# Expert stage of a vision tower: exponentials before the feature split, one similarity product a block earlier, other work behind each spread unit

### What does this kernel compute?

```python
sim = einsum(q, keys)                    # two halves of 64 keys each
sx, ix = top_k(sim[0], 8); sy, iy = top_k(sim[1], 8)
scores, pk = top_k(sx[..., :, None] + sy[..., None, :], 8)     # 8 of 64 pairs
indices = take_along_axis(ix * 64 + iy, pk)                    # 8 of 4096 experts
h = gelu(einsum(x, down_embed[indices]))
out = einsum(softmax(scores) * h, up_embed[indices])
```

### What was edited?

GpSimd computes the exponentials of the next even tile directly behind the product remainders, ahead of the feature split, and those of the odd tile behind the split. It leaves out the first of the eight scores of each head, whose difference to itself is zero: `exps` is set to 1.0 once, and 56 of 64 elements are computed per tile. TensorE forms the similarities of the first tile of a block (r = 0) at the end of the block two before it, not amid `up` of the block before, and ScalarE's copies follow. Behind each unit of the second spread TensorE runs three matmuls of `down` where it ran six; behind each unit of the first spread three of `up` where it ran six. ScalarE does the first gelus later.

```diff
@@ -448,6 +448,7 @@
             link(pool.memset(ident[:, :], 0.0))
             pool.affine_select(out=ident[:, :], in_=ident[:, :], compare_op=ALU.not_equal, fill=1.0,
                                base=0, pattern=[[-1, P]], channel_multiplier=1).then_inc(s_const, 1)
+            pool.memset(exps[:, :], 1.0)
             pool.memset(row_exp[:, :], float(np.exp(1.0))).then_inc(s_const, 1)
             pool.memset(neg_half[:, :], -0.5).then_inc(s_const, 1)
             pool.iota(iota8[:, :], pattern=[[1, TOPK]], base=0, channel_multiplier=0,
@@ -512,10 +513,14 @@
 
             def exps_step(T):
                 pool.wait_ge(s_ex, T + 1)
-                pool.tensor_tensor(exps_in[:, :].rearrange("p (h k) -> p h k", h=HEADS), score[:, :, :],
-                                   score[:, :, 0:1].to_broadcast([P, HEADS, TOPK]), ALU.subtract).then_inc(s_em, 1)
+                later = score[:, :, 1:TOPK]
+                e_in = exps_in[:, :].rearrange("p (h k) -> p h k", h=HEADS)[:, :, 1:TOPK]
+                pool.tensor_tensor(e_in, later, score[:, :, 0:1].to_broadcast([P, HEADS, TOPK - 1]),
+                                   ALU.subtract).then_inc(s_em, 1)
                 pool.wait_ge(s_em, T + 1)
-                pool.tensor_tensor(exps[:, :], row_exp[:, :], exps_in[:, :], ALU.pow).then_inc(s_e, 1)
+                pool.tensor_tensor(exps[:, :].rearrange("p (h k) -> p h k", h=HEADS)[:, :, 1:TOPK],
+                                   row_exp[:, 0:HEADS * (TOPK - 1)].rearrange("p (h k) -> p h k", h=HEADS), e_in,
+                                   ALU.pow).then_inc(s_e, 1)
 
             def split_features(i, parts, par):
 
@@ -532,27 +537,21 @@
                                        ring[:, ch % RING, :].rearrange("p (b t) -> p b t", t=16),
                                        act_parts[:, par, :, at:at + 16, 0], ALU.subtract).then_inc(s_lo, 1)
 
-            def block_rests(i, par, last=False):
+            def block_rests(i, par):
                 product_rests(i, par, 0)
                 product_rests(i, par, 1)
-                if not last:
+                exps_step(2 * i + 2)
+                if i + 2 < NBLK:
                     split_features(i + 2, feat_parts[par], par)
+                exps_step(2 * i + 3)
 
             split_features(1, feat_parts[1], 1)
             exps_step(0)
             exps_step(1)
-            block_rests(0, 0)
-            exps_step(2)
-            exps_step(3)
-            for i in range(1, NBLK - 2, 2):
-                for n in range(2):
-                    block_rests(i + n, 1 - n)
-                    exps_step(2 * (i + n) + 2)
-                    exps_step(2 * (i + n) + 3)
-            block_rests(NBLK - 2, 1, last=True)
-            exps_step(TILES - 2)
-            exps_step(TILES - 1)
-            block_rests(NBLK - 1, 0, last=True)
+            for i in range(NBLK - 1):
+                block_rests(i, i % 2)
+            product_rests(NBLK - 1, 0, 0)
+            product_rests(NBLK - 1, 0, 1)
 
 
         @block.scalar
@@ -687,23 +686,23 @@
             copy_sims(3, True)
             split_features(feat_parts[0], 0, 32)
             copy_turned(2)
+            copy_sims(4, True)
 
             def full_block(i, par, loads):
                 other = 1 - par
                 product_parts(i, par, 0, 0, 4)
                 copy_turned(2 * i + 1)
                 product_parts(i, par, 0, 4, 8)
-                copy_sims(2 * i + 2, True)
-                product_parts(i, par, 1, 0, 4)
+                product_parts(i, par, 1, 0, 8)
                 gelus(i + 1, other, 0, 1)
-                product_parts(i, par, 1, 4, 8)
-                gelus(i + 1, other, 1, 2)
                 copy_sims(2 * i + 3, True)
                 if loads is not None:
                     split_features(feat_parts[par], par, loads)
-                gelus(i + 1, other, 2, GATE)
+                gelus(i + 1, other, 1, GATE)
                 copy_turned(2 * i + 2)
                 gelus(i + 1, other, GATE, BQ)
+                if i + 2 < NBLK:
+                    copy_sims(2 * i + 4, True)
 
             for i in range(1, NBLK - 2, 2):
                 for n in range(2):
@@ -828,22 +827,23 @@
                                                        skip_group_check=True)
                         ins.then_inc(s_mom, 1)
 
-            def down_half(i, parts, q, b):
-
-                if b == 0:
+            def down_piece(i, parts, q, first, end):
+
+                if first == 0:
                     pe.wait_ge(s_a, 16 * i + q + 1)
-                for n, (w, x, c) in enumerate(PART_PRODUCTS):
+                for k in range(first, end):
+                    b, n = divmod(k, len(PART_PRODUCTS))
+                    w, x, c = PART_PRODUCTS[n]
                     ins = nc.tensor.matmul(ps[:, q % 2, b * GT:(b + 1) * GT],
                                            down_parts[:, 2 * q + b, w, c * EA:(c + 1) * EA],
                                            parts[:, x, c * GT:(c + 1) * GT],
                                            start=(n == 0), stop=(n == len(PART_PRODUCTS) - 1))
-                if b == 1:
+                if end == 2 * len(PART_PRODUCTS):
                     ins.then_inc(s_d, 1)
 
             def down(i, parts, first, end):
                 for q in range(first, end):
-                    for b in range(2):
-                        down_half(i, parts, q, b)
+                    down_piece(i, parts, q, 0, 2 * len(PART_PRODUCTS))
 
             pe.sem_inc(s_a, 2)
             pe.wait_ge(s_rowf, (HALVES * ROW_USES + 1) * BT)
@@ -900,7 +900,9 @@
 
             def sim(i, par, r, n):
 
-                turns = max(2 * i + r - (0 if r == 0 else 1), 0) if i else 0
+                turns = 2 * i - 1 if i > 1 and r == 0 else 2 * i
+                if r == 0 and n == 0 and i:
+                    pe.wait_ge(s_fsplit, i + 1)
 
                 bank6_free(turns, 2 * (2 * i + r) + n)
                 nc.tensor.matmul(ps[:, 6, :], part_ones[:, :], bias_parts[:, n * 512:(n + 1) * 512],
@@ -978,42 +980,43 @@
             for n in range(2):
                 sim(1, 1, 1, n)
             turn_picks(1, 0, 8)
-
-            def first_spread(i, other):
+            for n in range(2):
+                sim(2, 0, 0, n)
+
+            def first_spread(i, other, sim_halves):
 
                 for u in range(4):
                     spread(i, 0, u)
-                    up(i - 1, other, 1, 2 * u, 2 * u + 2)
+                    up(i - 1, other, 1, u, u + 1)
                     if u == 1:
-                        turn_picks(i, 1, 4 * i + 4)
+                        turn_picks(i, 1, sim_halves)
 
             def full_block(i, par):
 
                 other = 1 - par
-                first_spread(i, other)
-                up(i - 1, other, 1, 8, 16)
-                sim(i + 1, other, 0, 0)
-                up(i - 1, other, 1, 16, EB)
-                sim(i + 1, other, 0, 1)
-                pe.wait_ge(s_fsplit, i + 2)
+                first_spread(i, other, 4 * i + 6)
+                up(i - 1, other, 1, 4, EB)
                 for u in range(4):
                     spread(i, 1, u)
-                    down_half(i + 1, feat_parts[other], u // 2, u % 2)
+                    down_piece(i + 1, feat_parts[other], 0, 3 * u, 3 * u + 3)
                 up(i, par, 0, 0, 16)
                 sim(i + 1, other, 1, 0)
                 up(i, par, 0, 16, EB)
                 sim(i + 1, other, 1, 1)
-                down(i + 1, feat_parts[other], 2, GATE)
+                down(i + 1, feat_parts[other], 1, GATE)
                 turn_picks(i + 1, 0, 4 * i + 8)
                 down(i + 1, feat_parts[other], GATE, BQ)
+                if i + 2 < NBLK:
+                    for n in range(2):
+                        sim(i + 2, par, 0, n)
 
             for i in range(1, NBLK - 2, 2):
                 for n in range(2):
                     full_block(i + n, 1 - n)
             full_block(NBLK - 2, 1)
             last = NBLK - 1
-            first_spread(last, 1)
-            up(last - 1, 1, 1, 8, EB)
+            first_spread(last, 1, 4 * last + 4)
+            up(last - 1, 1, 1, 4, EB)
             for u in range(4):
                 spread(last, 1, u)
             up(last, 0, 0, 0, EB)
```

### What did one profiled run look like?

How to read it: one execution, slowest core, us unless ns; L and a number is a source line. 1 busy time by engine, 2 the same in 40 slices (tenths; PEclk the granted TensorE clock), 3 DMA queues, 4 the chain that set the end, 5 groups by cost and what they waited for, 6 DMA issues and landing times.

```text
span 981.8 us, 23161 instructions
## 1 busy us (share of the span) xinstructions
PE 835.6 (85%) x9472; PEld 656.8 (67%) x9504; DVE 713.7 (73%) x2361; ACT 328.6 (33%) x549; POOL 495.3 (50%) x246
## 2 busy tenths in 40 slices
PE   7989999899997964619969889789798799799878
PEld 5657788577785753417757677577676577577767
DVE  2766737576643758967878888788788698798980
ACT  0342312423121434204334244253253253343440
POOL 0123021122220446667467667577576675776672
PEclk9999999999998996859989989989899899899979
DMA  9800137100014000000000000000000000000000
GB/s 359 353 1 1 48 166 310 43 0 26 24 47 182 13 2 1 12 1 24 13 1 24 12 2 24 12 2 24 12 2 24 11 3 23 12 2 13 13 13 12
DMA packets 14258, 45.85 MB, mean 47 GB/s; under 512 B 1872, under 2 KB 10704, under 8 KB 12624
## 3 DMA queue, kind: packets, MB, share of 16 engines
q1 hardware_dynamic: 13152, 44.05, 11.7%
q10 hardware_dynamic: 1008, 0.42, 0.2%
HBM read 33.19 MB, written 11.27 MB: 45 GB/s over the span
## 4 chain that ended last, share of the span: by engine, by line
PE 58%; DVE 20%; POOL 11%; issue 8%; ACT 2%; DVEq 0%; POOLq 0%; ACTq 0%
PE ps L946 18%; PE ps L786 10%; POOL exps L518 9%; PE ps L804 6%; PE ps L909 6%; PE ps L933 6%; PE ps L836 5%; DVE arena L1313 5%; PE ps L765 2%; DVE pick L1247 2%; DVE arena L1312 2%; DVE arena L1314 2%; PE ps L866 1%; DVE arena L1315 1%; DVE score L1243 1%
## 5 line engine op out<-in xcount | busy, mean ns | idle before, releaser
L531 POOL TENSOR_TENSOR arena<-arena 128x512 f16<-128x512 f32 x144 | 229.6, 1638 | 90.9 <-ACT arena L656 90.9
L836 PE MATMUL ps<-arena 128*128 128x256 f16 x1728 | 210.6, 284 | 2.3 <-issue 2.2
L946 PE MATMUL ps<-arena 128*128 128x256 f16 x1728 | 202.5, 276 | 2.1 <-issue 1.4
L836 PEld LDWEIGHTS ps<-arena 128*128 128x128 f16 x1728 | 173.7, 102 | 34.7 <-issue 8.5
L518 POOL TENSOR_TENSOR exps<-row_exp,exps_in 128x64 f32<-128x64 f32 x18 | 189.8, 10545 | 1.4
L946 PEld LDWEIGHTS ps<-arena 128*128 128x128 f16 x1728 | 168.3, 99 | 31.7 <-issue 10.3
L656 ACT ACTIVATE arena<-arena 128x512 f16<-128x512 f32 x144 | 105.6, 783 | 102.3 <-DVE arena L1324 101.0
L1324 DVE SCALAR_TENSOR_TENSOR arena<-arena,prod_scale,ps 128x512 f32<-128x512 f32 x144 | 103.0, 746 | 45.3 <-PE ps L933 21.0
L647 ACT ACTIVATE arena<-ps,act_scale 128x512 f32<-128x512 f32 x144 | 98.6, 685 | 100.4 <-PE ps L836 100.4
L786 PE MATMUL ps<-arena 128*128 128x384 f32 x336 | 111.4, 487 | 4.4 <-ACT arena L590 4.4
L463 POOL TENSOR_TENSOR rstd<-var_eps,neg_half 128x3 f32<-128x3 f32 x24 | 20.5, 852 | 184.9 <-DVE var_eps L1060 184.9
(11 more groups left out here) (136 smaller groups left out, 888.4 us busy)
## 6 DMA issues: line engine op xcount, KB each, us to landing
arena<-in_patches SPq DMA_DIRECT2D x4, 1152.0 KB, 13.5
arena<-in_up SPq DMA_DIRECT2D x1, 4096.0 KB, 28.3
up_parts_dram<-arena SPq DMA_DIRECT2D x1, 4096.0 KB, 12.0
arena<-in_down SPq DMA_DIRECT2D x1, 4096.0 KB, 12.8
arena<-up_parts_dram SPq DMA_DIRECT2D x1, 4096.0 KB, 12.3
arena<-in_patches SPq DMA_DIRECT2D x6, 384.0 KB, 15.2
resid_dram<-arena SPq DMA_DIRECT2D x6, 384.0 KB, 2.3
feat_dram<-arena SPq DMA_DIRECT2D x6, 384.0 KB, 2.8
```

The lines of the kernel that those rows point to most:

```text
L531: pool.tensor_tensor(act_parts[:, par, :, at:at + 16, 1], ring[:, ch % RING, :].rearrange("p (b t) -> p b t", t=16), act_parts[:, par, :, ...
L836: ins = nc.tensor.matmul(ps[:, q % 2, b * GT:(b + 1) * GT], down_parts[:, 2 * q + b, w, c * EA:(c + 1) * EA], parts[:, x, c * GT:(c + 1) * ...
L946: ins = nc.tensor.matmul(ps[:, 7, r * DIM:(r + 1) * DIM], act_parts[:, par, b, r * P:(r + 1) * P, x], up_parts[:, b, w, :], start=(b == 0 ...
```

### What were the times without the change?

| | |
|---|---|
| median of 3 runs | 983.19 us (982.82 to 983.34) |
| the profiled execution | 983.59 us, span 981.8 us, mean granted TensorE clock 0.934 |
| TensorE matmul | 835.6 us busy (85% of the span) |
| VectorE | 713.7 us (73%) |
| GpSimd | 495.3 us (50%), 189.8 us of it in 18 powers at line 518, 10.545 us each |
| ScalarE | 328.6 us (33%) |
| chain that ended last | TensorE 58%, VectorE 20%, GpSimd 11%, issue 8%, ScalarE 2% |

### What was expected?

No engine was full; a loop through TensorE, VectorE and GpSimd closed each 72.0 us block. Saving 5.0 to 6.5 us in seven blocks and about 5 in block 0, taken as 43 us, gave 940 us, range 926 to 956.

### What happened to the run time?

The kernel now needs 3.8% less time.

The changed kernel takes 946.74 us (median of 4, 944.14 to 946.85) where 983.23 us were taken before: ratio 0.9623, 95% interval 0.9607 to 0.964. That is 36.5 us less, inside the forecast range of 926 to 956 us, and 6.5 us short of the 43 us that were summed.

The account below looks back on a forecast made before the run.

Parts of the forecast that it names:

- one wait, seen twice: GpSimd's exponential, 11 us in the queue before the feature split: VectorE waits 6.3 us for it, TensorE 6.3; to go whole.
- the moved similarities: Two similarity halves at the end of the block, on TensorE's own path: about 4 us.
- the other wait: TensorE's wait for VectorE's one-hots before the second spread: to grow from 1.6 us to 5 or 6.
- the three wide matmuls: Three wide matmuls behind each spread unit on TensorE: merely move work, no size given.
- the number of blocks: Saving of 5.0 to 6.5 us in seven blocks and about 5 in block 0: 40 to 50 us, taken as 43.
- The feared other side: Longer wait lowers granted clock, VectorE's one-hots slow, moved 4 us add to every block: about 995 us; chance of slower 0.04.

### Why was the prediction right, and where its sum was off?

**Right: the loss was one wait, seen twice.** The prediction said that GpSimd's exponential stood 11 us behind a feature split that waited for ScalarE, and that VectorE and TensorE each lost 6.3 us a block behind it. This is the main cause of the measured 36.5 us. With GpSimd's order changed and nothing else the kernel took 939.06 us; with the whole change but that order it took 983.34 us, ratio 0.9984. With the order as it was, but ScalarE's half of the split made earlier, it took 944.87 us, so it was the wait for ScalarE that cost, and the order is one way round it. In the changed kernel's block that begins at 631.01 the exponential of 56 elements was done at 677.65 and VectorE came to its sum at 679.71: a margin of 2.1 us, where the prediction had counted on 3.9 (769.6 against 773.5).

**Right: the moved similarities cost TensorE time, and lengthen the other wait.** The prediction put the wait before the second spread at 5 to 6 us, the time from second spread to the next block at 45.5 us, and the block at 65.5 to 67 us. Measured in blocks 1 to 6: 5.0 to 5.3 us (4.3 in block 1), 45.3 to 46.2 us, and 65.6 to 66.6 us. What it did not draw from this is that the kernel is better without that move: with the similarities put back and the rest kept it took 942.47 us, and the order with the smaller exponential, and no early similarities, took 937.75 us (ratio 0.9528; with the early similarities added to that it was 0.9624, 9 us more). They had been hidden where TensorE waits for VectorE's one-hots anyway. With the order alone it is VectorE's one-hots that close a block, and TensorE stands idle for 3.58 us ahead of them; the two similarity halves, 4.9 us with the wait for ScalarE's copy between them, fill that and run over it, and blocks 1 to 6 are 0.7 to 1.6 us longer for it.

**Right: the three wide matmuls move work.** With six again behind each unit the changed kernel took 948.32 us, against 946.74 (ratios 0.9624 and 0.9623).

**Wrong in size: the number of blocks, and the block it was read from.** The sum took 5.0 to 6.5 us in each of seven blocks and about 5 us in block 0, and settled on 43 us, which leaves 5.4 us a block. Block 7 gained nothing: it took 64.24 us before and 64.20 after, because its part of GpSimd's program never had a feature split ahead of the exponentials (there is no block 9 to split for). That stood in the code and was overlooked. The six others gained 5.1 us each on average, the lower end, since the block that was read (72.0 us) was among the longest: blocks 1 to 6 took 71.2 us on average. The start of the stage, up to block 1, gained 6.35 us rather than 5. So 30.7 us in six blocks and 6.35 us ahead of them, less 0.3 us in the tail, make the 36.8 us by which the spans differ. Most of what is missing from 43 us is block 7.

**The feared other side did not come.** The prediction named 995 us, without a sum, for the case that the longer wait before the second spread lowers the granted clock, that GpSimd's earlier work slows VectorE's one-hots, and that the moved similarities add to every block. The longer wait does go with a lower granted clock: 0.94 over the 20.3 us that end with it and 0.90 over the 21.7 us behind it, full speed being 2.4 GHz. (With the order alone, which has hardly any wait there, it was 0.92 and 1.00 ahead of the second spread and behind it.) But the wait of 6.3 us that went away had done the same: 0.87 and 0.89 over the two windows of the kernel before that meet just behind its end, with the clock behind the busy times.

```profile
766.30:781.40 15.10, 8.76 (x76) 7.59 (x75) 7.77 (x63) 5.24 (x8) 11.95 (x3) 0.87 0.05 13
781.40:795.30 13.90, 12.14 (x98) 10.00 (x95) 13.52 (x36) 6.68 (x12) 10.84 (x2) 0.89 0.01 1
```

The block's mean is 0.95 in both kernels. Nor were the next one-hots slowed: they took 1.22, 4.42, 1.22 and 1.22 us, the first two of them beside an exponential of GpSimd. The moved similarities did cost, but only those 9 us in all.

### What carries over to other kernels?

When an engine with idle time appears in the chain that ended last, look at what stands ahead of the wanted instruction in its own queue and what that waits for: half of GpSimd's time was idle, and one instruction of 1.16 us in the wrong place cost 45 us (984.51 to 939.06 with the order alone). Work that lies in a wait of its engine is free there; moved to another place it costs what exceeds the wait that it finds there (here 4.9 us of similarities met a wait of 3.58 us, and a block grew by 0.7 to 1.6 us). And before a saving is multiplied by the number of iterations, check in the code which iterations have the cost, and in the trace whether the one that was read is typical.

### What did the runs show of the hardware?

VectorE's one-hot instructions and GpSimd's remainders slow each other, by far more than a few per cent. The 128x2048 operation takes 1.22 us with GpSimd idle and 2.30 us beside the remainders, the 128x8192 one 4.42 and 5.38 us; eight remainders take 10.4 us with other VectorE work and 15.2 us where the last of them run beside the one-hots. With VectorE's search of the top keys moved in between, so that the one-hots run when GpSimd has finished, all were at their short times, and that version, with its other moves on TensorE and ScalarE, took 933.22 us; what the search's move is worth by itself was not measured. The Trainium skill, in "SBUF — State Buffer", section "Who interferes with whom", has a rule for this: a VectorE instruction with two inputs in SBUF contends with a GpSimd instruction that reads SBUF, for a pair of ports that one of them holds as an exclusive lock, so that the one that starts second is blocked. The remainders fit it: each of the three slowed one-hots lost 0.96 to 1.08 us, less than one remainder takes (1.30 us). By that rule the one-hots beside the exponential, which also reads SBUF and runs for 9.27 us, should have been held up until its end as well; the trace of the changed kernel shows them at 1.22 and 4.42 us there.

```profile
682.14 9.27 POOL L521 TENSOR_TENSOR exps<-row_exp,exps_in 128x56 f32<-128x56 f32 x1
...
687.10 1.22 DVE L1315 TENSOR_TENSOR arena<-iota_row,turned 128x2048 f16<-128x2048 f16 x1
688.35 4.42 DVE L1316 TENSOR_TENSOR arena<-iota_row,turned 128x8192 f16<-128x8192 f16 x1
```

So a long record of GpSimd is not a lock for its whole length. What sets the exponential apart from the remainders in this is not shown.

The exponential's time goes with its elements: 10,545 ns for 64 of a row and 9,274 ns for 56, a ratio of 0.879 where the elements give 0.875.
